# Packing the K=64 projections of an attention and expert kernel, and scheduling all its engines anew

### What does this kernel compute?

```python
# layer 0: 16 heads of 8; q, k, v from x (K = 128), context k and v (K = 64)
k  = _heads(x @ Wk + bk);            att  = where(causal, q @ k^T * scale, -inf)
kc = _heads(cross_input @ Wck + bck); attc = qc @ kc^T * scale
vc = _heads(cross_input @ Wcv + bcv)
y  = softmax(att) @ v + softmax(attc) @ vc;  x = x + y @ Wp + bp
x  = x + shared(ln(x)) + top-3 of 15 experts
# layer 1: 16 heads of 32; a1 over x, then a2 over the context (yn has 64 channels)
k = einsum('btc,hcd->bhtd', yn, wk);  v = einsum('btc,hcd->bhtd', yn, wv)
x_out = x + concat_heads(softmax(q @ k^T / sqrt(32)) @ v) @ li1_w + li1_b
x_out = x_out + gelu(ln(x_out) @ li2_w + li2_b) @ li3_w + li3_b
x = x + shared(ln(x)) + top-8 of 64 experts
```

### What was edited?

- The last attention's key and value projections from the context (`pk`, `pv` with K = 64) become one step, `kv`: the weights lie one above the other (`wkv3`), the context is copied into both halves of its page by two activations, and key products run on rows 0 to 63, value products on rows 64 to 127.
- The first layer's context products use all 128 rows (the padded rows of the weights are zero).
- Two mask products of 128 columns for each head of the first attention become one of 256.
- A wait is left out if another wait implies it through the waits of other steps (`seen`), and the two semaphores of a stack become one.
- The scheduler has new lengths, priorities, buffer limits (`A` 5, 31 pages) and a model of a slow clock. `FILL` is off, so `keep_warm` issues nothing.

```diff
-POOLS = {"bank": 8, "sums": 1, "moe": 1, "page": 29, ... "turn": 1, "A": 4, "B": 4}
-MOST = 8
+POOLS = {"bank": 8, "sums": 1, "moe": 1, "page": 31, ... "turn": 1, "A": 5, "B": 4}
+MOST = 10
-PERIOD = 15000
-SWITCH = 40000
+OFFSETS = [0, 16239, 32478, 48717, 64957, 81196, 96435, 112675]
+BIAS = {"r3": -1000, "vc": 7000, "rstd": -1000, "half": -8000, "pk": -8000, "gout": 1000}
+SWITCH = 20000
+WINDOW = 3413
+BUSY = 0.30
+FILL = False
...
-        add("ACT", "cc", (0,), 285, ...
+        add("ACT", "cc", (0,), 560, ...
-                add("PE", "sa", (a, c), 720 if a == 0 else 230, ...
+                add("PE", "sa", (a, c), 870 if a == 0 else 340, ...
+                if n == 1 and i == 1:
+                    add("PE", "kv", (u,), 1090, [keys], take=[("bank", ("pk", n, u)), ("bank", ("pv", n, u))] + ...
...
-        prio = {s: s.key[0] * PERIOD + asap[s.name, s.key] for s in steps}
+        prio = {s: OFFSETS[s.key[0]] + asap[s.name, s.key] + BIAS.get(s.name, 0) for s in steps}
...
+                while now >= (window + 1) * WINDOW:
+                    slow = used < BUSY * WINDOW
+                    window, used = window + 1, 0.0
+                if slow:
+                    at[e] += at[e] - now
+                    self.slow += at[e] - now
+                used += s.dense
...
+    def look_back(self, s):
+        who, turn = self.rank[s.name, s.key]
+        seen = {}
+        waits = [] if s.name == "pair" else list(s.after)
...
+        for use in waits:
+            for e, i in self.seen[use].items():
+                seen[e] = max(seen.get(e, -1), i)
...
-                waited[eng.engine, who] = turn
+            for who, turn in PLAN.seen[step_of(name, key)].items():
+                waited[eng.engine, who] = max(waited.get((eng.engine, who), -1), turn)
...
-                return pe.matmul(dst[96:P, 0:S], col("wk1", c * 32, 32)[0:CC], page(b, "cT", 0)[0:CC, :], ...
+                return pe.matmul(dst[96:P, 0:S], col("wk1", c * 32, 32), page(b, "cT", 0)[:, :], ...
...
+                    masks = mask_qk[:, :].unsqueeze(1).to_broadcast([P, T, P])
                     for dst in four:
-                        for t in range(T):
-                            pe.matmul(dst[:, 2 * t * P:2 * t * P + P], identb[:, :], mask_qk[:, :], start=t == 0, stop=False,
-                                      skip_group_check=True)
+                        pe.matmul(dst[:, :].rearrange("p (t n) -> p t n", t=T)[:, :, 0:P], identb[:, :], masks, start=True, stop=False,
+                                  skip_group_check=True)
...
+            def kv(b, u):
+                for s, v in still(pe, "cc", b, 1):
+                    pe.wait_ge(s, v)
...
+                to_k, to_v = begin(b, "pk", 1, u), begin(b, "pv", 1, u)
+                w, src = col("wkv3"), page(b, "cT", 1)
+                for x in (0, 1):
+                    pe.matmul(to_k[:, x * S:(x + 1) * S], w[0:CC, (2 * u + x) * P:(2 * u + x + 1) * P], src[0:CC, :], start=True, stop=True,
+                              tile_position=(0, 0), skip_group_check=True)
+                    ins = pe.matmul(to_v[:, x * S:(x + 1) * S], src[CC:P, u * P:(u + 1) * P], w[CC:P, x * S:(x + 1) * S], start=True, stop=True,
+                                    tile_position=(CC, 0), skip_group_check=True)
+                return ins
...
-                dst, src = page(b, "cT", m)[0:CC, :], bank(b, "tx", m)[0:CC, 0:S]
+                for half in (slice(0, CC), slice(CC, P)):
+                    dst, src = page(b, "cT", m)[half, :], bank(b, "tx", m)[0:CC, 0:S]
```

More of the change, by code:

```diff
@@ L61 @@
 COLS, NCOLS = columns()
-POOLS = {"bank": 8, "sums": 1, "moe": 1, "page": 29, "stage": 2, "slot0": 2, "slot1": 5, "probs": 3, "X": 6, "ctx": 6,
-         "V0": 2, "V1": 2, "negmax": 4, "rr": 2, "pair": 4, "norm": 16, "front": 1, "hold": 2, "turn": 1, "A": 4, "B": 4}
-MOST = 8
+POOLS = {"bank": 8, "sums": 1, "moe": 1, "page": 31, "stage": 2, "slot0": 2, "slot1": 5, "probs": 3, "X": 6, "ctx": 6,
+         "V0": 2, "V1": 2, "negmax": 4, "rr": 2, "pair": 4, "norm": 16, "front": 1, "hold": 2, "turn": 1, "A": 5, "B": 4}
+MOST = 10
 BRIEF = ("S", "mhl", "G", "yT", "br", "X1")
-PERIOD = 15000
-SWITCH = 40000
+OFFSETS = [0, 16239, 32478, 48717, 64957, 81196, 96435, 112675]
+BIAS = {"r3": -1000, "vc": 7000, "rstd": -1000, "half": -8000, "pk": -8000, "gout": 1000}
+SWITCH = 20000
 SP_ISSUE = 600
@@ L78 @@
 STACK1 = 3
+BY_DMA = ("load", "store", "out0", "back0", "stack1", "rows", "pair")
 class Step:
@@ L87, in __init__, with dense @@
         self.end = None
-        rows = name in ("sa", "sb") and key[1] < 2
-        tall = name in ("pk", "pv") and key[1] == 1
-        self.mode = "rows" if rows else "columns" if name in ("va", "su", "p0") else "half" if tall or name == "w0" else ""
+        first_scores = name in ("sa", "sb") and key[1] < 2
+        self.mode = "rows" if first_scores else "columns" if name in ("va", "su", "p0") else "half" if name == "kv" else ""
+        self.dense = dense(name, key, ns) if eng == "PE" else 0
+def dense(name, key, ns):
+    if name in ("sa", "sb") and key[1] > 1:
+        return 162
+    if name == "sa":
+        return (545, 160)[key[1]]
+    if name == "sb":
+        return (130, 174)[key[1]]
+    if name == "va" and key[1] < 2:
+        return (187, 249)[key[1]]
+    if name == "mt":
+        return 14
+    if name == "ro":
+        return (50, 213)[key[1]]
+    return ns
 def chain(b):
@@ L120, in moe @@
     def moe(m, n):
-        add("PE", "ro", (m,), 430, [("tc", (n,))], take=[("bank", ("ro", m)), ("moe", (m,))], give=[("page", ("xT", n))])
+        add("PE", "ro", (m,), 420, [("tc", (n,))], take=[("bank", ("ro", m)), ("moe", (m,))], give=[("page", ("xT", n))])
         add("DVE", "r1", (m,), (595, 780)[m], [("ro", (m,))], give=[("bank", ("ro", m))])
@@ L130, in moe @@
             add("POOL", "pair", (m, g), 530, [("ro", (m,))], take=[("pair", (m, g))], late=2800)
-        add("PE", "mf", (m,), 300, [("cslo", (m,))], take=[("bank", ("moe", m))])
+        add("PE", "mf", (m,), 460, [("cslo", (m,))], take=[("bank", ("moe", m))])
         for e in range(NEXP[m]):
@@ L149, in chain @@
     add("PE", "tx", (0,), 230, [("lns", (0,))], take=[("bank", ("tx", 0)), ("page", ("cT", 0))])
-    add("ACT", "cc", (0,), 285, [("tx", (0,))], give=[("bank", ("tx", 0))])
+    add("ACT", "cc", (0,), 560, [("tx", (0,))], give=[("bank", ("tx", 0))])
     for c in range(NC):
-        add("PE", "p0", (c,), 455, [("tc", (0,)), ("cc", (0,))], take=[("bank", ("p0", c))] + ([("stage", ("0",))] if c == 0 else []),
+        add("PE", "p0", (c,), 460, [("tc", (0,)), ("cc", (0,))], take=[("bank", ("p0", c))] + ([("stage", ("0",))] if c == 0 else []),
             give=[("page", ("xT", 0)), ("page", ("cT", 0))], behind=[("p0", (0,))] if c else [])
@@ L158, in chain @@
             give=[("stage", ("0",)), ("front", ())], behind=[("out0", (0,))] if i else [], late=WRITE)
-    add("PE", "w0", (), 960, [("tc", (0,)), ("cc", (0,))], take=[("bank", ("w0",)), ("V0", ())],
+    add("PE", "w0", (), 870, [("tc", (0,)), ("cc", (0,))], take=[("bank", ("w0",)), ("V0", ())],
         give=[("page", ("xT", 0)), ("page", ("cT", 0))])
@@ L176, in chain @@
             for c in (2 * g, 2 * g + 1):
-                add("PE", "sb", (a, c), 165 if a == 0 else 230, [("rows", (a, g))],
+                add("PE", "sb", (a, c), 285 if a == 0 else 340, [("rows", (a, g))],
                     take=[(x, ("sb", a, h)) for h in range(4 * c, 4 * c + 4) for x in ("bank", "B")] + [("probs", (a, c))],
@@ L220, in chain @@
             add("PE", "tx", (1,), 230, [("lnp", (4,))], take=[("bank", ("tx", 1)), ("page", ("cT", 1))], give=[("page", ("xh", 4))])
-            add("ACT", "cc", (1,), 400, [("tx", (1,))], give=[("bank", ("tx", 1))])
+            add("ACT", "cc", (1,), 890, [("tx", (1,))], give=[("bank", ("tx", 1))])
         keys = ("yc", ()) if n == 0 else ("cc", (1,))
@@ L225, in chain @@
             for u in (0, 1):
+                if n == 1 and i == 1:
+                    add("PE", "kv", (u,), 1090, [keys], take=[("bank", ("pk", n, u)), ("bank", ("pv", n, u))] + ([] if u else [("stage", (n, i)), ("V1", (n,))]),
+                        give=[kpage] + ([] if u else [("turn", (n,))]), behind=[("kv", (0,))] if u else [("pq", (n, 1))])
+                    add("ACT", "hi", (n, i, u), 494, [("kv", (u,))])
+                    add("DVE", "lo", (n, i, u), 597, [("hi", (n, i, u))], give=[("bank", ("pk", n, u))])
+                    add("ACT", "v", (n, u), 494, [("kv", (u,))], give=[("bank", ("pv", n, u))])
+                    continue
                 add("PE", name, (n, u), 864, [("tc", ((2, 4)[n],))] if i == 0 else [keys],
@@ L230, in chain @@
                 add("DVE", "lo", (n, i, u), 597, [("hi", (n, i, u))], give=[("bank", (name, n, u))])
-        for t in range(T):
+        for t in range(T * (n == 0)):
             add("PE", "pv", (n, t), 864, [keys], take=[("bank", ("pv", n, t))] + ([("V1", (n,))] if t == 0 else []), give=[kpage],
```

(82 more changed lines are left out.)

50 lines of the change are left out of this document (27 added, 23 removed).

### What did one profiled run look like?

One profiled execution on the slowest core, in us unless ns is written; L12 is line 12 of the kernel. 1 busy time (PEld: TensorE's weight loads), 2 busy tenths in 40 slices (PEclk: granted clock), 3 DMA queues, 4 the chain that ended last, 5 costly groups with the idle time before them and its releaser, 6 DMA issues.

```text
span 1203.2 us, 24713 instructions
## 1 busy us (share of the span) xinstructions
PE 1092.7 (91%) x9660; PEld 818.0 (68%) x9660; DVE 711.3 (59%) x1956; ACT 668.1 (56%) x1427; POOL 332.7 (28%) x558
## 2 busy tenths in 40 slices
PE   7578979899999989999999889989999999999998
PEld 2334736658767758767786667557878786777786
DVE  4448383774966965664853693465845745736242
ACT  2154636365566456555757347665556577464753
POOL 4012131223432404242321131333212432231231
PEclk9987988999899889889999899979889999899998
DMA  7431436145153513444435642314361634325332
GB/s 251 153 116 50 156 99 167 64 123 152 46 122 98 130 30 89 98 99 115 114 83 117 185 99 55 130 39 123 76 163 50 156 97 107 76 80 129 85 83 67
DMA packets 47316, 128.42 MB, mean 107 GB/s; under 512 B 12640, under 2 KB 17760, under 8 KB 46944
## 3 DMA queue, kind: packets, MB, share of 16 engines
q1 hardware_dynamic: 35680, 89.08, 28.2%
q0 software_dynamic: 11520, 37.76, 10.7%
HBM read 60.73 MB, written 14.68 MB: 63 GB/s over the span
## 4 chain that ended last, share of the span: by engine, by line
PE 64%; DVE 15%; DMA 7%; SPq 5%; ACT 4%; issue 3%; POOL 1%; POOLq 0%; DVEq 0%; ACTq 0%
PE bank L1123 10%; PE bank L1110 9%; DVE t_negmax L1453 7%; PE bank L997 4%; PE bank L1046 4%; DMA t_pair<-in_pieces 4%; PE bank L1132 4%; PE bank L1163 4%; PE bank L1023 3%; PE bank L960 3%; DVE t_negmax L1452 2%; PE bank L1190 2%; SPq L637 2%; PE bank L1198 2%; PE bank L1116 2%
## 5 line engine op out<-in xcount | busy, mean ns | idle before, releaser
L1278 ACT ACTIVATE t_probs<-bank 128x512 f32<-128x512 f32 (+1 forms) x512 | 252.0, 586 | 80.8 <-PE bank L997 43.0
L1453 DVE TENSOR_REDUCE t_negmax<-bank 128x2 f32<-128x512 f32 x384 | 238.9, 682 | 59.6 <-PE bank L960 43.5
L1328 ACT ACTIVATE t_page<-bank,t_resident 128x256 f32<-128x256 f32 x288 | 130.9, 480 | 112.0 <-PE bank L1116 95.4
L1110 PE MATMUL bank<-t_page,t_pair 128*128 128x256 f32 x576 | 175.8, 404 | 11.5 <-DMA t_pair<-in_pieces 9.6
L1556 DVE TENSOR_TENSOR t_page<-bank,t_page 128x256 f32<-128x256 f32 x248 | 97.7, 420 | 124.8 <-ACT t_page L1328 117.9
L1123 PE MATMUL bank<-t_pair,t_page 128*128 128x128 f32 x1152 | 150.2, 278 | 4.2 <-ACT t_page L1328 2.3
L1123 PEld LDWEIGHTS bank<-t_pair,t_page 128*128 128x128 f32 x1152 | 140.9, 193 | 12.3 <-ACT t_page L1328 5.1
L843 POOL DMA_DIRECT2D t_pair<-in_pieces x144 | 80.3, 559 | 198.3 <-PE bank L1123 194.8
L1116 PE MATMUL bank<-t_CS,t_pick 128*128 128x256 f32 x248 | 119.8, 483 | 0.0
L1110 PEld LDWEIGHTS bank<-t_page,t_pair 128*128 128x128 f32 x576 | 92.8, 197 | 32.4 <-DMA t_pair<-in_pieces 15.3
L739 POOL TENSOR_TENSOR t_rstd<-t_ve,t_minus_half 128x2 f32<-128x2 f32 x80 | 56.2, 705 | 197.3 <-DVE t_ve L1395 142.2
(11 more groups left out here) (144 smaller groups left out, 1721.7 us busy)
## 6 DMA issues: line engine op xcount, KB each, us to landing
t_pair<-in_pieces POOLq DMA_DIRECT2D x144, 256.0 KB, 3.4
t_slot1q<-t_stage_hi SPq DMA_DIRECT2D x128, 128.0 KB, 2.4
t_slot1k<-t_stage_hi SPq DMA_DIRECT2D x128, 128.0 KB, 2.5
hold<-t_stage_hi SPq DMA_DIRECT2D x32, 256.0 KB
t_slot0q<-hold SPq DMA_DIRECT2D x16, 512.0 KB, 4.4
t_slot0k<-hold SPq DMA_DIRECT2D x16, 512.0 KB, 5.1
t_slot1q<-t_stage_lo SPq DMA_DIRECT2D x64, 128.0 KB, 2.6
t_slot1k<-t_stage_lo SPq DMA_DIRECT2D x64, 128.0 KB, 2.5
```

The costliest lines, as they stand in the source:

```text
L1110: ins = pe.matmul(dst[:, 0:S], expert(b, m, e)[:, 0:C], page(b, "xT", (1, 6)[m])[:, :], start=True, stop=True)
L1278: return act.activation(probs[inst("probs", b, a, h // 4)][:, h % 4, 0:n], bank(b, "sb", a, h)[:, 0:n], ACT.Exp, scale=scale)
L1328: return act.activation(page(b, "G", m, e)[:, :], bank(b, "eu", m, e)[:, 0:S], f, bias=col(bias, e, 1))
L1453: return dve.tensor_reduce(to[:, 0:T, x], src[:, :].rearrange("p (t n) -> p t n", t=T), AX.X, ALU.max, negate=True)
```

### What were the times without the change?

| | before |
|---|---|
| median of 3 runs | 1207.86 us (1204.19 to 1208.64) |
| profiled execution | 1204.95 us, span 1203.2 us |
| PE busy | 1092.7 us, 91% |
| PE weight loads busy | 818.0 us, 68% |
| DVE, ACT, POOL busy | 711.3, 668.1, 332.7 us |
| mean granted TensorE clock | 0.939 |
| chain that ended last | PE 64%, DVE 15%, DMA 7%, SP queue 5%, ACT 4% |

### What happened to the run time?

Run time went down by 3.5%.

The changed kernel takes 1165.36 us (median of 4 runs, 1163.51 to 1168.52) against 1206.41 us for the kernel before (4 runs): a ratio of 0.9652, 95% interval 0.9626 to 0.9678, or 41 us less. Forecast were 1183 us, 25 us less than before.

The account below looks back on a forecast made before the run. TensorE was taken to bound the kernel. Of 21 us less TensorE work 15 were counted at the end, with some 10 us of idle time won back: 1207.9 - 25 = 1183 us, between 1158 and 1207 us.

Parts of the forecast that it names:

- That TensorE bounds the kernel: Whole kernel: TensorE busy 1092.7 of 1203.2 us, so less work shortens the end by most of its size if kept full.
- 15 of 21 us of work at the end: TensorE's work: 21 us saved, 15 counted at the end, the rest turning into waits for copies and banks.
- Keys and values side by side: Last key and value projections on 64 rows, 37.4 us in all: run on two array halves, they save 14 us.
- Masks: Mask products, 24.3 us for 256 instructions: half as many instructions save between nothing and 12 us, taken as 6.
- The first layer's full-height products: First layer's products at full height: a saving of about 1 us of TensorE work.
- Some 10 us of idle time won back: TensorE's 110.5 us idle: a fifth bank for maxima, more pages and fewer waits win back some 10 us.
- The three waits that the forecast named: First attention's waits for mask rows, maxima and its banks: 11.1 + 7.0 + 6.5 = 24.6 us, called the longest named.
- The strongest way to the other side: New order leaves 37 us more idle time and more low-clock stretches: 15 won, 37 lost, 1230 us; slower given 0.09.
- The order as a whole: Scheduler's new order, called the uncertain part: with a fifth bank, more pages and fewer waits, some 10 us less idle time.

### Why was the prediction right, and which terms were wrong?

The main cause of the measured 41 us has two parts, and each was put back by itself. The first is less work for TensorE, whose busy time fell from 1092.7 to 1019.2 us. The largest part of that, 26.5 us, is the first layer's context product, which no longer runs on 64 rows beside three neighbours on 128: with the 64 rows put back alone the kernel took 13 us longer by the ratios (17 by the medians), and with 128 rows alone the kernel before gained 15 us. The second part is the scheduler's new settings: with all of them put back and the new products kept the kernel took 1201.2 us, only 0.75% less than before, and with the new settings over the first layer's old products it gained 1.7%. Both together gained 3.5%, some 1% more than the sum, an excess that is only a little clear of the noise.

The direction was forecast for a reason that the runs bear out. That the time fell inside 1158 to 1207 us is in part luck: the sum put the largest term of TensorE's work at 1 us and the new order too low, and it counted idle time as won that in fact was lost.

- **That TensorE bounds the kernel and that less of its work shortens the end, if the order keeps TensorE as full: right, with the condition not met.** The forecast counted 15 of 21 us of work at the end. For one product that rate held: 13 to 17 of 21 us with the 64 rows put back alone, 15 of 24 us with the 128 rows alone in the kernel before. For the whole it did not: 41 of the 73.5 us reached the end, and with all settings put back 9 of 37 us.
- **Keys and values side by side, put at 14 us of TensorE's work: right.** The groups took 20.9 + 16.5 us before, and 17.0 us in shared stretches after. Some of the old time fell at the low clock; with that halved the saving is 15 us. No run put this product back alone, so what it is worth at the end isn't shown.
- **Masks, put at 6 us: somewhat too high.** All products of that step went from 58.9 to 54.9 us; half as many instructions with the same columns saved 2.6 us in the mask group.
- **The first layer's full-height products, put at "about 1 us" without a reason: the step that failed.** The products of queries, keys and context keys took 45.0 us of TensorE before and 18.5 after, 26.5 us less, the largest single term; the step of the values saved about the 1 us (11.5 to 10.2 us). The profile's groups told it beforehand: the 64 products on 64 rows filled 24.6 us, their 192 neighbours 25.0 us, and one block lasted 1.10 us, 0.45 us once all four had 128 rows. The Trainium skill, page "TensorEngine Tiling (Array Packing)", section "Key Properties", says that a change of the tiling mode, not just of the tile, drains the engine. The trace fits that: the 64-row pair starts 0.31 us after the last 128-row product before it has started, while passes of equal height follow each other in 0.20 to 0.24 us.
- **Some 10 us of idle time won back by the fifth bank, more pages and fewer waits: wrong.** Idle time rose by 37 us. The three waits that the forecast named fell from 24.6 to 17.3 us, but they were not the three longest (a wait of 9.6 us for expert weights and one of 8.7 us for the first score product were passed over), and all idle time before the first layer's score and mask products rose from 53.5 to 68.4 us. With the left-out waits put back the kernel took 1159.3 us, so leaving them out bought nothing. The buffers do matter in this order: with the old limits put back alone it took 48 us more (1213.6 us), but not as a term that adds to others.
- **The strongest way to the other side, an order with a third more idle time (37 us) and 1230 us:** the idle time rose by just that, and the kernel still became faster, because TensorE's busy time fell by over three times the 21 us in the sum. Part of the idle time is what the cut leaves behind: with the 64-row product put back it was 137.2 instead of 147.6 us. The low clock moved more than it grew: 160 us of the span were granted at 1.2 GHz and 147 before, but TensorE was busy in 112 of them and in 127 before.
- **The order as a whole was put too low.** The forecast gave it 10 us, through idle time. In the changed kernel its settings are worth 36 us (1201.2 to 1165.4 us; 33 by the ratios to the kernel before, 0.9925 and 0.9652). What they do is not one thing: putting back buffers, priorities or step lengths alone gave 1213.6, 1219.0 and 1188.9 us, so the three are fitted to each other. Part of TensorE's gain is the order's too: the second layer's score products, themselves unchanged, went from 159.6 to 142.1 us, and stood at 154.0 us with all settings put back (150.5, 137.2 and 142.0 us if half of what fell at the low clock is taken off). With the left-out waits put back they took 140 us, so it isn't the waits. One that follows another adds 119 ns, one that starts after a wait its whole length of some 385 ns; counted outside the low clock, 46 started after a wait before and 17 after. These fewer waits were longer ones: idle time before these products rose from 12.5 to 21.0 us.

What stays open is by which path the order gains. At about equal work and equal idle time, 148.6 and 147.6 us, the old settings leave TensorE busy at the 1.2 GHz level for 183 us and the new ones for 112 us. Dummy matmuls that raised the mean clock from 0.91 to 0.94 brought back only 5 to 6 of the 36 us, and in the traced execution about half of what they sped up went into waiting. So the low clock goes with the worse order, and how much of it is the cause wasn't settled. Nor was it tried whether another set of fitted settings would do as well with the old products.

### What carries over to other kernels?

In a group of products that share the array by tiles, give every member the same number of rows, padding weights with zeros if need be: one shorter member made each block 2.4 times as long here. Look in the groups by shape for a small group whose busy time equals that of a much larger neighbour. And when the work of the bounding engine changes, plan the order again: here the new products gained 0.75% under the old settings and 3.5% together with new ones, and settings fitted together can't be judged one at a time.

### What did the runs show of the hardware that was not expected?

- A 64-row product did not overlap with 128-row products in other column tiles (0.56 us, then 0.54 us), while four tiles of equal height start together and take 0.21 to 0.24 us a pass. Two 64-row products in different halves of the array did overlap (17.0 us for both groups). The Trainium skill, page "TensorE: Matmul & The Clock Gate", section "Part 3: Packing small matmuls — row/col tiling", has tiles of one array overlap with starts about 4 ns apart; here the four column tiles start 6 to 7 ns apart (155.47 us for the first, 155.49 us for the fourth).
- A lower mean clock did not always cost time: four runs of the kernel with the 64-row product put back had mean clocks of 0.928, 0.929, 0.961 and 0.962 and took 1182.6, 1182.0, 1182.1 and 1180.2 us. In the traced one of 0.928 the granted clock is at 0.5 almost without a break from 20 to 82 us; a trace of the same order with all of the first layer's old products, of mean clock 0.956, has no such stretch before 105 us. That the runs at 0.96 differ in this early stretch is likely but not recorded. With the old scheduling the time did follow the clock: over nine runs from 0.906 (1205.8 us) to 0.921 (1192.9 us).
- The span of one set of products moved with the scheduler's settings alone by 4%, at 961 to 965 us of full-clock work (1166.8 to 1217.2 us).
